# Group 0 in two halves at the start of a graph-attention and expert kernel, with VectorE normalising it

## The chip, the cores and the metric

The kernel runs on one core of a Trainium2 chip. The metric is the device time of one execution in microseconds. Before the change it is 263.54 us (median of 3 runs, 262.68 to 263.66).

## The reference

64 graphs of 128 nodes with 128 features each go through one graph-attention layer and one layer of routed experts, all in fp32.

```
xn   = layernorm(x)                                    # (x - mean) / sqrt(var + 1e-5), per node
q, k, v = relu(xn @ Wq + bq), relu(xn @ Wk + bk), relu(xn @ Wv + bv)
att  = softmax((q @ k.T) * adj - 9e15 * (1 - adj))     # per graph, 128 x 128
x1   = x + relu((att @ v) @ Wo + bo)
xl   = layernorm(x1)
w    = top-2 of 8 experts per graph, from mean(xl) @ Wr + br, with capacity and softmax
y    = sum over the 2 experts of w * (gelu(xl @ W1[e] + b1[e]) @ W2[e] + b2[e])
out  = x1 + layernorm(y + xl) * gamma + beta
```

Only the first two lines of this, for the first group of graphs, are touched by the change.

## The kernel before

The 64 graphs are worked on in 16 groups of 4 (G = 4). A tile of a group is 128 partitions (the nodes) by 512 columns (4 graphs of 128 features). The program is written by hand for each engine: every engine has its own list of instructions in a fixed order, and semaphores tie the lists together. There is no planner.

The attention stage is a software pipeline over steps s = 0, 1, 2, ... In step s TensorE (PE) transposes the normalised input of group s into `bank_t` and projects it to q, k and v (L979 to L999), does the scores and the product of v with Wo for group s - 1, and the attention product for group s - 2. After 16 steps come the routing and then the experts' stage, which the change leaves alone.

What a group needs before PE can take it up is a chain over four engines. SyncE (SP) loads x of the group into `x_res` and the adjacency into `adj_sb` (`load_x` L262, `load_adj` L276). VectorE (DVE) takes the statistics per graph (`bn_stats` at L629 in `x_stats`) and turns them into mean and variance (`bn_aggr` L715). GpSimd (POOL) computes the inverse root (`norms`, L383: `ln_var` L390, `neg_mean` L392, a power of -0.5 into `rstd` L395) and the normalised input `xn`, one instruction per graph (`normalise`, L374, instruction at L378). PE transposes the four graphs (L934), ScalarE (ACT) copies the transpose from PSUM into `xnT` (L511), and PE projects it with three matmuls of 512 columns (L984). ACT adds the bias and applies relu (L475). All of that is done for whole groups.

At the beginning the order is as follows. SP issues x of group 0, x of group 1, the adjacency of groups 0 and 1, then x of groups 2 and 3 (each after the group two before it has landed), then Wo and bo. POOL sets up constants and then issues the loads of Wq, Wk and Wv itself (L371, one semaphore for the three). ACT issues four small loads of bias rows. PE warms up with nine matmuls of ones (`keep_busy`, L917, `WARM[0]` = 9; a fp32 matmul counts as two PE instructions), then transposes the bias rows into `bank_t` (L927), and DVE copies them out as columns (`bias_columns`, L613, before its step -1 goes on). The biases are needed by ACT's relu. DVE starts its steps at s = -3 and POOL at s = -2, so that group 0 and group 1 run through the same code as the others.

## Time and profile before

| | |
|---|---|
| time, median of 3 runs | 263.54 us (262.68 to 263.66) |
| time of the profiled execution | 262.93 us |
| its span, first to last instruction | 261.1 us |
| granted TensorE clock, mean over the span | 0.968 |
| busy share of the span | PE 94%, DVE 79%, ACT 67%, POOL 66% |
| attention stage, from PE's first transpose of group 0 | from 8.8 us on |
| routing | about 125 to 133 us |
| experts' stage | about 133 us to the end |

The span is read as three stages one after the other. The change is in the first 15 us of it. PE is busy from 1.24 us on, but until 7.6 us with the matmuls of ones alone.

### The profile page before, as it was taken

How to read it: one execution, taken by the hardware profiler on the slowest of the kernel's cores; microseconds unless marked ns; L12 is line 12 of the kernel's file. 1: busy time of each engine (PE TensorE's matmuls, PEld its weight loads, DVE VectorE, ACT ScalarE, POOL GpSimd, SP SyncE). 2: the span in 40 equal slices, each digit the busy share in tenths (PEclk: the TensorE clock that was granted, in tenths of full speed). 3: DMA queues.
4: the chain of work that ended last, by engine and by line, in shares of the span. 5: the costliest groups of instructions: out<-in, count | busy, mean ns of one | idle time of the engine just before them, and what ended most of it. 6: DMA issues, size and time to landing. Idle time of an engine off the chain costs nothing.

```text
span 261.1 us, 6700 instructions
## 1 busy us (share of the span) xinstructions
PE 245.5 (94%) x1774; PEld 213.7 (82%) x1774; DVE 205.1 (79%) x883; ACT 175.5 (67%) x556; POOL 172.8 (66%) x312
## 2 busy tenths in 40 slices
PE   8799999999999999979699999999999999999980
PEld 6467777777777777758469999999999999999980
DVE  3355878988888877786731699999999999999995
ACT  1368989989999999982353666666666666666640
POOL 6886499899999999648010555566655566655553
PEclk9999999999999999999856999999999999999997
DMA  6733323443332222482125676766767776877412
GB/s 199 188 107 77 111 80 98 147 126 118 123 121 82 84 80 84 158 243 76 49 82 176 207 227 210 230 224 193 216 204 235 239 233 204 237 229 222 115 36 80
DMA packets 50331, 40.15 MB, mean 154 GB/s; under 512 B 3691, under 2 KB 45766, under 8 KB 50294
## 3 DMA queue, kind: packets, MB, share of 16 engines
q1 hardware_dynamic: 48000, 35.77, 43.5%
q10 hardware_dynamic: 2198, 3.75, 5.3%
q8 instruction: 16, 0.26, 0.5%
q0 software_dynamic: 96, 0.20, 0.2%
q14 instruction: 21, 0.17, 0.2%
HBM read 14.90 MB, written 4.23 MB: 73 GB/s over the span
## 4 chain that ended last, share of the span: by engine, by line
PE 77%; DVE 7%; POOL 6%; issue 3%; ACT 3%; DMA 1%; POOLq 0%; SPq 0%; DVEq 0%; ACTq 0%
PE bank_q L1066 6%; PE bank_k L1066 6%; PE bank_p L1066 6%; PE bank_v L1077 6%; PE bank_w L1077 5%; PE bank_y L1066 5%; PE bank_t L1077 5%; PE bank_s L1077 5%; PE bank_q L984 4%; PE bank_v L984 4%; PE bank_k L984 4%; PE bank_w L942 4%; PE bank_s L942 4%; PE bank_y L942 4%; PE bank_p L934 4%
## 5 line engine op out<-in xcount | busy, mean ns | idle before, releaser
L862 DVE SCALAR_TENSOR_TENSOR x_res<-xl_res,rstd,x_res 128x128 f32<-128x128 f32 x64 | 35.8, 594 | 1.0 <-POOL rstd L443 0.8
L440 POOL TENSOR_SCALAR z_var<-mv 128x2 f32<-128x2 f32 (+1 forms) x33 | 6.5, 196 | 43.0 <-DVE mv L847 43.0
L395 POOL TENSOR_TENSOR rstd<-ln_var,neg_half 128x8 f32<-128x8 f32 (+1 forms) x21 | 28.3, 1349 | 0.0
L378 POOL TENSOR_SCALAR xn<-x_res,neg_mean,rstd 128x128 f32<-128x128 f32 x64 | 27.7, 448 | 0.5
L432 POOL TENSOR_TENSOR x_res<-x_res,beta_bc 128x512 f32<-128x512 f32 x16 | 21.6, 1350 | 9.3 <-DVE w_bc L807 9.3
L378 POOL TENSOR_SCALAR xl<-x_res,neg_mean,rstd 128x128 f32<-128x128 f32 x60 | 26.0, 447 | 1.6
L587 ACT ACTIVATE hT<-bank_k,w_pick 128x128 f32<-128x128 f32 x64 | 18.3, 368 | 13.2 <-PE bank_k L1066 13.2
L428 POOL TENSOR_TENSOR xl_res<-xl_res,b2bc 128x512 f32<-128x512 f32 x15 | 20.3, 1357 | 9.1 <-DMA b2bc<-bias_scratch 9.1
L587 ACT ACTIVATE hT<-bank_q,w_pick 128x128 f32<-128x128 f32 x64 | 18.2, 368 | 11.9 <-PE bank_q L1066 11.9
L587 ACT ACTIVATE hT<-bank_y,w_pick 128x128 f32<-128x128 f32 x64 | 18.3, 368 | 10.7 <-PE bank_y L1066 10.7
L587 ACT ACTIVATE hT<-bank_p,w_pick 128x128 f32<-128x128 f32 x64 | 18.3, 368 | 10.2 <-PE bank_p L1066 10.2
L443 POOL TENSOR_TENSOR rstd<-z_var,neg_half 128x2 f32<-128x2 f32 (+1 forms) x33 | 23.0, 697 | 2.7
L484 ACT ACTIVATE prob<-score,neg_max 128x128 f32<-128x128 f32 x64 | 24.8, 390 | 0.0
L853 DVE SCALAR_TENSOR_TENSOR xl_res<-xl_res,mv,gamma_bc 128x128 f32<-128x128 f32 x64 | 22.8, 356 | 0.0
L494 ACT ACTIVATE bank_y<-bank_y,rden 128x128 f32<-128x128 f32 x64 | 17.9, 354 | 1.5 <-PE bank_y L942 1.5
L1066 PE MATMUL bank_q<-xlT_res,w_pick 128*128 128x128 f32 x128 | 17.9, 285 | 0.4 <-ACT w_pick L575 0.4
L942 PE MATMUL bank_y<-vw,probT 128*128 128x128 f32 x128 | 17.1, 276 | 1.1 <-DVE x_res L668 1.1
L841 DVE BATCH_NORM_STATS2 stats<-xl_res 128x6 f32<-128x128 f32 x64 | 18.1, 282 | 0.0
L1066 PE MATMUL bank_k<-xlT_res,w_pick 128*128 128x128 f32 x128 | 17.9, 285 | 0.0
L1066 PE MATMUL bank_p<-xlT_res,w_pick 128*128 128x128 f32 x128 | 17.8, 284 | 0.0
L942 PEld LDWEIGHTS bank_y<-vw,probT 128*128 128x128 f32 x128 | 15.7, 192 | 2.5 <-ACT probT L518 1.4
L942 PE MATMUL bank_w<-wo_sb,vT 128*128 128x128 f32 x128 | 17.1, 277 | 0.3 <-ACT vT L475 0.3
(131 smaller groups left out, 677.6 us busy)
## 6 DMA issues: line engine op xcount, KB each, us to landing
w_pick<-w_sb SPq DMA_DIRECT2D x124, 129.0 KB, 2.7
x_res<-in_x SPq DMA_DIRECT2D x16, 256.0 KB, 3.6
adj_sb<-in_adj SPq DMA_DIRECT2D x16, 256.0 KB, 3.2
xl_res<-xl SPq DMA_DIRECT2D x16, 256.0 KB, 2.3
out<-x_res SPq DMA_DIRECT2D x15, 256.0 KB, 3.1
b2bc<-bias_scratch ACTq DMA_DIRECT2D x14, 256.0 KB, 3.6
w_sb<-in_L_ffn_W SPq DMA_DIRECT2D x1, 1024.0 KB, 5.7
b2bc<-bias_scratch SPq DMA_DIRECT2D x1, 256.0 KB, 3.5
```

Of the source, the lines that this page charges most:

```text
L378: op = nc.gpsimd.tensor_scalar(dst[:, j * D:(j + 1) * D], graph(x_res, g * G + j), neg_mean[:, par, at:at + 1], rstd[:, par, at:at + 1], A ...
L395: nc.gpsimd.tensor_tensor(rstd[:, par, lo:hi], ln_var[:, par, lo:hi], neg_half[:, lo:hi], ALU.pow).then_inc(ln_ready, 1)
L432: nc.gpsimd.tensor_tensor(by_graph(group(x_res, g)), by_graph(group(x_res, g)), repeat(beta_bc[:, :], G), ALU.add).then_inc(shifted, 1)
L443: nc.gpsimd.tensor_tensor(rstd[:, par, cut], z_var[:, par, cut], neg_half[:, cut], ALU.pow).then_inc(z_rstd_ready, 1)
L484: last = nc.scalar.activation(prob[:, j * P:(j + 1) * P], score[:, j * P:(j + 1) * P], ACT.Exp, scale=-1.0, bias=neg_max[:, par, j:j + 1], ...
L587: last = nc.scalar.activation(hT[:, j, at:at + P], h_banks[j][:, at:at + P], ACT.Gelu, bias=w1_pick[:, b % PICKS, k, FF + f:FF + f + 1])
L853: vec.scalar_tensor_tensor(graph(xl_res, b), graph(xl_res, b), mv[:, b // G % 2, b % G, 0:1], gamma_bc[:, :], ALU.subtract, ALU.mult).then ...
L862: vec.scalar_tensor_tensor(graph(x_res, b), graph(xl_res, b), rstd[:, b // G % 2, b % G:b % G + 1], graph(x_res, b), ALU.mult, ALU.add).th ...
L942: op = nc.tensor.matmul(dst[:, cut], left[:, cut], right[:, cut] if right.shape[-1] == GD else right, start=True, stop=True)
L984: nc.tensor.matmul(dst[:, :], w[:, :], xnT[:, :], start=True, stop=True).then_inc(done, 1)
L1066: op = nc.tensor.matmul(h_banks[j][:, at:at + P], w1_pick[:, b % PICKS, k, f * P:(f + 1) * P], graph(xlT_res, b), start=True, stop=True)
L1077: op = nc.tensor.matmul(y_banks[j][:, k * D:(k + 1) * D], hT[:, j, (k * FC + f) * P:(k * FC + f + 1) * P], w2_sb[:, bass.ds(at[k] + f * D, ...
```

## The change

- Loads. SP issues x of group 0 as two loads of two graphs each (semaphores `first_x` and `x_in[0]`), then x of group 1, the adjacency of group 0, Wo and bo, x of group 2, the adjacency of group 1, x of group 3. Wq, Wk and Wv are issued from ACT's queue with a semaphore each, Wq and Wk ahead of the small bias rows and Wv between them; POOL issues no loads any more.
- Group 0 goes through statistics, mean and variance, inverse root, normalising, transposes, copy and projections in halves of two graphs. POOL takes the two inverse roots (`first_norms`, without `neg_mean`); DVE normalises both halves itself with (x - mean) * rstd.
- Group 1 is normalised by both: graphs 0 and 1 by DVE, graphs 2 and 3 by POOL.
- PE's warm-up has five matmuls of ones in place of nine. The transpose of the bias rows moves between group 0's projections and goes to another PSUM bank (`bank_y`), and DVE's copies of it stand after the statistics of group 1.
- DVE's and POOL's steps start at s = 0; what the steps before did for groups 0 to 2 is written out ahead of them.

```diff
-WARM = (9, 11, 1, 1, 0)
+WARM = (5, 11, 1, 1, 0)
@@ sync
-            load_x(0)
-            load_adj(0)
-            load_x(1)
+            half = G // 2
+            for lo, landed in ((0, first_x), (half, x_in[0])):
+                sp.dma_start(x_res[:, lo * D:(lo + half) * D].rearrange("p (g n) -> p g n", g=half),
+                             x_v[:, lo:lo + half, :]).then_inc(landed, 16)
+            sp.dma_start(by_graph(group(x_res, 1)), x_v[:, G:2 * G, :]).then_inc(x_in[1], 16)
+            sp.dma_start(by_graph(adj_sb[:, 0, :]), adj_v[:, 0:G, :]).then_inc(adj_in[0], 16)
             sp.dma_start(wo_sb[:, :], Wo).then_inc(wo_in, 16)
             sp.dma_start(bo_bc[:, :], bo.unsqueeze(0).broadcast_to([P, D])).then_inc(wo_in, 16)
+            sp.wait_ge(x_in[0], 16)
+            sp.dma_start(by_graph(group(x_res, 2)), x_v[:, 2 * G:3 * G, :]).then_inc(x_in[0], 16)
+            sp.dma_start(by_graph(adj_sb[:, 1, :]), adj_v[:, G:2 * G, :]).then_inc(adj_in[1], 16)
+            sp.wait_ge(x_in[1], 16)
+            sp.dma_start(by_graph(group(x_res, 3)), x_v[:, 3 * G:4 * G, :]).then_inc(x_in[1], 16)
@@ gpsimd
-            for dst, src in ((wq_sb, Wq), (wk_sb, Wk), (wv_sb, Wv)):
-                pool.dma_start(dst[:, :], src).then_inc(qkv_w_in, 16)
...
-                    normalise(xn[:, (c + 1) % 2, :], g, (c + 1) % 2, 0, xn_ready)
+                    normalise(xn[:, (c + 1) % 2, :], g, (c + 1) % 2, 0, xn_ready,
+                              range(G // 2, G) if g == 1 else range(G))
...
+            def first_norms(cut, mv_ready, var_ready, ready):
+                pool.wait_ge(mv_ready, 1)
+                nc.gpsimd.tensor_scalar(ln_var[:, 0, cut], mv[:, 0, cut, 1], LN_EPS, 1.0,
+                                        ALU.add, ALU.mult).then_inc(var_ready, 1)
+                pool.wait_ge(var_ready, 1)
+                nc.gpsimd.tensor_tensor(rstd[:, 0, cut], ln_var[:, 0, cut], neg_half[:, cut],
+                                        ALU.pow).then_inc(ready, 1)
+
             pool.wait_ge(const_ready, 3)
-            for s in range(-2, GROUPS + 3):
+            first_norms(slice(0, G // 2), first_mv, first_var, first_rstd)
+            first_norms(slice(G // 2, G), ln_mv_ready, ln_var_ready, ln_ready)
+            norms(-1)
+            for s in range(0, GROUPS + 3):
                 step(0, s)
@@ scalar
+            act.dma_start(wq_sb[:, :], Wq).then_inc(q_w_in, 16)
+            act.dma_start(wk_sb[:, :], Wk).then_inc(k_w_in, 16)
             for n, src in enumerate((bq, bk, bv)):
                 act.dma_start(bias_rows[n:n + 1, :], src.unsqueeze(0)).then_inc(rows_in, 16)
+            act.dma_start(wv_sb[:, :], Wv).then_inc(v_w_in, 16)
...
-                if live(g):
+                if g == 0:
+                    act.wait_ge(first_T, 1)
+                    nc.scalar.activation(xnT[:, 0:GD // 2], b_t[:, 0:GD // 2],
+                                         ACT.Copy).then_inc(first_xnT, 1)
+                    act.wait_ge(xnT_in_psum, 1)
+                    nc.scalar.activation(xnT[:, GD // 2:GD], b_t[:, GD // 2:GD],
+                                         ACT.Copy).then_inc(xnT_ready, 1)
+                elif live(g):
@@ vector (stats_of: bn_stats per graph; mean_var: bn_aggr per graph)
+            def normalise(g, graphs, done):
+                for j in graphs:
+                    op = nc.vector.tensor_scalar(
+                        xn[:, g % 2, j * D:(j + 1) * D], graph(x_res, g * G + j),
+                        mv[:, g % 2, j, 0:1], rstd[:, g % 2, j:j + 1], ALU.subtract, ALU.mult)
+                op.then_inc(done, 1)
+
+            low, high = range(G // 2), range(G // 2, G)
+            dve.wait_ge(first_x, 16)
+            stats_of(0, low, first_stats)
+            dve.wait_ge(first_stats, 1)
+            mean_var(0, low, first_mv)
+            dve.wait_ge(x_in[0], 16)
+            stats_of(0, high, stats1_done)
+            dve.wait_ge(stats1_done, 1)
+            mean_var(0, high, ln_mv_ready)
+            dve.wait_ge(first_rstd, 1)
+            dve.wait_ge(first_mv, 1)
+            normalise(0, low, first_xn)
+            dve.wait_ge(x_in[1], 16)
+            stats_of(1, low, None)
+            dve.wait_ge(ln_ready, 1)
+            normalise(0, high, xn_ready)
+            stats_of(1, high, stats1_done)
+            dve.wait_ge(stats1_done, 2)
+            mean_var(1, range(G), ln_mv_ready)
+            bias_columns()
+            dve.wait_ge(ln_ready, 2)
+            normalise(1, low, half_xn)
+            dve.wait_ge(x_in[0], 16 * 2)
+            dve.wait_ge(ln_mv_ready, 1)
+            stats_of(2, range(G), stats1_done)
+
+            run_steps(dve, step, 0, 6, 12, GROUPS + 5)
@@ tensor
-            pe.wait_ge(rows_in, 16 * 4)
-            nc.tensor.transpose(b_t[:, 0:NROWS], bias_rows[:, :],
-                                ident[0:NROWS, 0:NROWS]).then_inc(cols_in_psum, 1)
-            pe.wait_ge(cols_ready, 2)
-            pe.wait_ge(qkv_w_in, 16 * 3)
...
+                pe.wait_ge(first_xn, 1)
+                halves(0, first_T)
+                pe.wait_ge(q_w_in, 16)
+                pe.wait_ge(first_xnT, 1)
+                half_of(wq_sb, b_q, 0)
+                pe.wait_ge(xn_ready, 1)
+                halves(half, xnT_in_psum)
+                pe.wait_ge(k_w_in, 16)
+                half_of(wk_sb, b_k, 0)
+                pe.wait_ge(v_w_in, 16)
+                half_of(wv_sb, b_v, 0)
+                pe.wait_ge(rows_in, 16 * 4)
+                nc.tensor.transpose(b_y[:, 0:NROWS], bias_rows[:, :],
+                                    ident[0:NROWS, 0:NROWS]).then_inc(cols_in_psum, 1)
+                pe.wait_ge(xnT_ready, 1)
+                half_of(wq_sb, b_q, half).then_inc(q_in_psum, 1)
+                half_of(wk_sb, b_k, half).then_inc(k_in_psum, 1)
+                half_of(wv_sb, b_v, half).then_inc(v_in_psum, 1)
...
                 if live(g):
                     pe.wait_ge(xn_ready, g + 1)
+                    if g == 1:
+                        pe.wait_ge(half_xn, 1)
```

Here `halves` transposes two graphs of `xn` into their half of `bank_t`, and `half_of` is one matmul of 256 columns.

## Rows read from the trace of the kernel before

**Rows 1.** The page, chain that ended last: shares of the span by engine.
```profile
PE 77%; DVE 7%; POOL 6%; issue 3%; ACT 3%; DMA 1%; POOLq 0%; SPq 0%; DVEq 0%; ACTq 0%
```

**Rows 2.** The chain that ended last, 0 to 30 us: start us, us, what.
```profile
1.23 3.48 DMA x_res<-in_x
...
19.37 1.16 PE bank_w L942 x8
```

**Rows 3.** The timeline, 0 to 20 us: start, us, engine, line, operation, idle before.
```profile
1.24 6.35 PE L920 MATMUL bank_p<-ones 128*128 128x256 f32 x18 [1.24 <-POOL neg_half L364]
...
3.69 0.87 DVE L629 BATCH_NORM_STATS2 stats<-x_res 128x6 f32<-128x128 f32 x4 [3.69 <-DMA x_res<-in_x]
4.73 0.38 DVE L715 BATCH_NORM_AGGREGATE mv<-stats 128x2 f32<-128x6 f32 x4 [0.17 <-DMA x_res<-in_x]
...
5.29 0.20 POOL L390 TENSOR_SCALAR ln_var<-mv 128x4 f32<-128x4 f32 x1 [1.81 <-DVE mv L715]
...
5.73 1.05 POOL L395 TENSOR_TENSOR rstd<-ln_var,neg_half 128x4 f32<-128x4 f32 x1
6.89 1.74 POOL L378 TENSOR_SCALAR xn<-x_res,neg_mean,rstd 128x128 f32<-128x128 f32 x4
7.52 0.23 PE L927 MATMUL bank_t<-ident,bias_rows 19*128 19x19 f32 x1
...
8.77 0.63 PE L934 MATMUL bank_t<-ident,xn 128*128 128x128 f32 x4 [1.02 <-POOL xn L378]
...
9.44 0.60 ACT L511 ACTIVATE xnT<-bank_t 128x512 f32<-128x512 f32 x1 [7.42 <-PE bank_t L934]
...
10.09 1.12 PE L984 MATMUL bank_q<-xnT,wq_sb 128*128 128x512 f32 x2 [0.69 <-ACT xnT L511]
...
11.05 1.02 PE L984 MATMUL bank_k<-xnT,wk_sb 128*128 128x512 f32 x2
...
11.25 0.69 ACT L475 ACTIVATE qT<-bank_q,bias_cols 128x512 f32<-128x512 f32 x1 [1.22 <-PE bank_q L984]
...
12.77 0.60 PE L934 MATMUL bank_t<-ident,xn 128*128 128x128 f32 x4
...
13.21 1.06 PE L942 MATMUL bank_s<-kT,qT 128*128 128x128 f32 x8
...
17.57 0.60 PE L934 MATMUL bank_t<-ident,xn 128*128 128x128 f32 x4
```

**Rows 4.** Line 920's matmuls that run in 4:5 and in 6:7 us: duration min/median/max.
```profile
L920 PE MATMUL bank_p<-ones x4: 634/634/634, 3.5 to 4.8; 128*128 128x256 f32 x4
...
L920 PE MATMUL bank_p<-ones x7: 379/379/413, 5.7 to 7.0; 128*128 128x256 f32 x7
```

**Rows 5.** Windows around the routing: stretch, PE busy, granted clock, DMA share, GB/s.
```profile
127.00:128.00 1.00, 0.54 (x6) 1.00 0.00 0
128.00:129.00 1.00, 0.62 (x2) 0.80 0.00 0
...
137.00:138.00 1.00, 1.00 (x6) 0.50 0.15 33
```

**Rows 6.** Transfers: a window with line 920 alone, and Wv's issue with us to landing.
```profile
2.50:3.00 0.50, 0.50 (x2) 0.41 (x2) 1.00 1.09 330
...
wv_sb<-in_L_gnn_Wv POOLq DMA_DIRECT2D x1, 64.0 KB, 4.7
```

**Rows 7.** Three lines' instructions: duration ns min/median/max, first and last start, forms.
```profile
L443 POOL TENSOR_TENSOR rstd<-z_var,neg_half x33: 547/706/715, 147.7 to 258.1; 128x2 f32<-128x2 f32 x31, 128x1 f32<-128x1 f32 x2
...
L732 DVE TENSOR_SCALAR xl<-x_res,neg_mean,rstd x4: 343/345/346, 123.9 to 124.7; 128x128 f32<-128x128 f32 x4
...
L862 DVE SCALAR_TENSOR_TENSOR x_res<-xl_res,rstd,x_res x64: 318/342/1089, 150.2 to 258.8; 128x128 f32<-128x128 f32 x64
```

**Rows 8.** The timeline of DVE and of POOL, 200 to 204 us.
```profile
202.88 1.17 DVE L862 SCALAR_TENSOR_TENSOR x_res<-xl_res,rstd,x_res 128x128 f32<-128x128 f32 x2
...
202.26 1.38 POOL L428 TENSOR_TENSOR xl_res<-xl_res,b2bc 128x512 f32<-128x512 f32 x1
```

More of the change, by code:

```diff
@@ L179, in build @@
         x_in = [sem(f"x_in{n}") for n in range(2)]
+        q_w_in, k_w_in, v_w_in = sem("q_w_in"), sem("k_w_in"), sem("v_w_in")
         adj_in = [sem(f"adj_in{n}") for n in range(2)]
-        qkv_w_in, wo_in, rows_in, late_w_in, w1_in, w2_in = (
-            sem(n) for n in ("qkv_w_in", "wo_in", "rows_in", "late_w_in", "w1_in", "w2_in"))
+        wo_in, rows_in, late_w_in, w1_in, w2_in = (
+            sem(n) for n in ("wo_in", "rows_in", "late_w_in", "w1_in", "w2_in"))
+        first_x, first_stats, first_mv, first_var, first_rstd = (
+            sem(n) for n in ("first_x", "first_stats", "first_mv", "first_var", "first_rstd"))
+        first_xn, first_T, first_xnT, half_xn = (
+            sem(n) for n in ("first_xn", "first_T", "first_xnT", "half_xn"))
         zeroed, ident_ready, const_ready = sem("zeroed"), sem("ident_ready"), sem("const_ready")
@@ L370, in _, with normalise @@
                                     channel_multiplier=1).then_inc(ident_ready, 1)
-            for dst, src in ((wq_sb, Wq), (wk_sb, Wk), (wv_sb, Wv)):
-                pool.dma_start(dst[:, :], src).then_inc(qkv_w_in, 16)
-            def normalise(dst, g, par, ln, ready):
-                for j in range(G):
+            def normalise(dst, g, par, ln, ready, graphs=range(G)):
+                for j in graphs:
                     at = ln * G + j
@@ L615, in bias_columns @@
                 dve.wait_ge(cols_in_psum, 1)
-                nc.vector.tensor_copy(bias_cols[:, :], b_t[:, 0:3]).then_inc(cols_ready, 1)
+                nc.vector.tensor_copy(bias_cols[:, :], b_y[:, 0:3]).then_inc(cols_ready, 1)
                 nc.vector.tensor_copy(w1v[:, :, FF:W1C],
-                                      b_t[:, 3:NROWS].rearrange("p (e c) -> p e c", e=E)
+                                      b_y[:, 3:NROWS].rearrange("p (e c) -> p e c", e=E)
                                       ).then_inc(cols_ready, 1)
@@ L678, in step @@
                 draining = isinstance(s, int) and s >= GROUPS
-                if isinstance(s, int) and s == -1:
-                    bias_columns()
                 g = s - 1
@@ L700, in step @@
                     out_stats(s - 3)
-                if s >= 0 and live(s + 3):
+                if live(s + 3):
                     dve.wait_ge(ln_mv_ready, s + 2)
@@ L704, in step @@
                     dve.wait_ge(x_in[odd], 16 * (i + (c + 3) // 2 + 1))
-                if s >= 0:
-                    x_stats(range(G))
+                x_stats(range(G))
                 if live(s + 2):
@@ L716, in step @@
                     op.then_inc(ln_mv_ready, 1)
-                if s < 0:
-                    x_stats(range(G))
                 if not draining or is_last(s - 2, GROUPS):
@@ L741, in step, with stats_of, mean_var @@
                     out_stats(s - 2)
-            run_steps(dve, step, -3, 6, 12, GROUPS + 5)
+            def stats_of(g, graphs, done):
+                for j in graphs:
+                    op = nc.vector.bn_stats(stats[:, g % 2, j, :], graph(x_res, g * G + j))
+                if done is not None:
+                    op.then_inc(done, 1)
+            def mean_var(g, graphs, done):
+                for j in graphs:
+                    op = nc.vector.bn_aggr(mv[:, g % 2, j, :], stats[:, g % 2, j, :])
+                op.then_inc(done, 1)
+            def normalise(g, graphs, done):
+                for j in graphs:
+                    op = nc.vector.tensor_scalar(
+                        xn[:, g % 2, j * D:(j + 1) * D], graph(x_res, g * G + j),
+                        mv[:, g % 2, j, 0:1], rstd[:, g % 2, j:j + 1], ALU.subtract, ALU.mult)
+                op.then_inc(done, 1)
+            low, high = range(G // 2), range(G // 2, G)
[24 more added lines that the diff above has]
+            run_steps(dve, step, 0, 6, 12, GROUPS + 5)
             count = [0]
@@ L945, in products, with first_projections, halves, half_of @@
                 op.then_inc(done, 1)
+            def first_projections():
+                half = G // 2
+                def halves(lo, done):
+                    for j in range(lo, lo + half):
+                        op = nc.tensor.transpose(b_t[:, j * P:(j + 1) * P],
+                                                 xn[:, 0, j * P:(j + 1) * P], ident[:, :])
+                    op.then_inc(done, 1)
+                def half_of(w, dst, lo):
+                    cols = slice(lo * P, (lo + half) * P)
+                    return nc.tensor.matmul(dst[:, cols], w[:, :], xnT[:, cols], start=True,
+                                            stop=True)
+                pe.wait_ge(first_xn, 1)
[16 more added lines that the diff above has]
+                half_of(wv_sb, b_v, half).then_inc(v_in_psum, 1)
             def step(i, c):
@@ L949, in step @@
                 g = s
-                if live(g):
+                if g == 0:
+                    first_projections()
+                elif live(g):
                     pe.wait_ge(xn_ready, g + 1)
+                    if g == 1:
+                        pe.wait_ge(half_xn, 1)
                     wait(pe, xnT_ready, g)
@@ L979, in project @@
                 def project(w, dst, done, free):
-                    if live(s):
+                    if live(s) and s > 0:
                         pe.wait_ge(xnT_ready, s + 1)
```

## The prediction

> **What bounds the kernel now.** I read the page's chain first: PE holds 77% of the span [rows 1], so what comes late at the beginning is hardly caught up later, since PE has few holes to catch up in. Then the chain and the timeline of the first 20 us. There PE does nothing useful until 8.77 us: it waits for x of group 0, statistics, root and normalising. The chain goes through a landing: x of group 1, issued at 1.23 and landed at 4.71 [rows 2], because DVE's list waits for it before group 0's `bn_aggr` at 4.73; group 0's own statistics began at 3.69 [rows 3]. Then come `ln_var` (5.29), the root (5.73, 1.05 us), four normalising instructions on POOL (6.89, 1.74 us), four transposes (8.77), a copy (9.44, 0.60 us) and the projections from 10.09 on. Group 1's transposes stand at 12.77, right behind group 0's v, then group 0's scores at 13.21 and group 2's transposes at 17.57 [rows 3]. The first hole of PE after that ends with the product at 19.37 [rows 2], which waits for ACT's v of group 1. The change is worth what these marks (12.77, 17.57, 19.37) come earlier, not what group 0's first transposes do.
>
> **The change part by part.** I take times from the span's start.
>
> Landing of the first half. A whole load was in use 3.69 us after the start. Half of it is 128 KB less, at 330 GB/s 0.40 us: 3.29. Wq now goes out at the same moment on another queue; if its 64 KB come in between, 0.20 more: 3.49 [rows 3, 6]. No gain at all would be 3.69. I take 3.4. The second half is 0.4 later and hidden behind the first half's statistics.
>
> Statistics and root of two graphs. Four `bn_stats` took 0.87 and four `bn_aggr` 0.38, with 0.17 between; two take about 0.48 and 0.23 by the spacing in these groups, which makes 4.28. From there 0.18 to POOL, 0.20 for `ln_var` and 0.09 to the next instruction [rows 3]: 4.75. A root of two columns takes 0.71 [rows 7], against 1.05 for four, and `neg_mean`, which stood between, goes: 5.46.
>
> Normalising on DVE. The instruction is shown once, four of line 732 at 0.345 with starts 0.26 apart [rows 7]; two take 0.61, so 5.50 to 6.11. POOL took 1.74 for four. PE answers 0.14 later as it did at 8.77: first transposes at 6.25.
>
> First half on PE. Two transposes 0.41 with their tail, copy of 256 columns (0.30 if the 0.60 of 512 columns scales, 0.60 if nothing does; 0.43 taken, since a part of it is fixed), then half of q at 7.18. A projection of 512 columns holds PE for 0.86 (11.05 to 12.77 is two of them [rows 3]), a half 0.43. Meanwhile POOL makes the second root (5.50 to 6.50), DVE does two `bn_stats` of group 1 and the second normalising (6.55 to 7.16). That is before PE is through with the half of q at 7.61, so from there PE's list counts: two transposes 0.22, halves of k and v 0.86, the bias rows some 0.1 of PE, then three halves 1.29. The copy of the second half (0.43) is hidden behind the halves of k and v. End of v: 10.1, against 12.77 before. This is 2.7 us, but it is not the gain.
>
> What is late next: group 1's normalised input. DVE ends its statistics at 8.11, POOL takes 0.18 + 0.44 + 1.02 as before to 9.75 and normalises two graphs (0.88, starting 0.14 later) until 10.77; DVE's two are done at 10.41. PE transposes group 1 at 10.91 in place of 12.77: 1.86 earlier, with PE idle for 0.8 before it. ACT's k is there (relu of q from 9.4, 0.69, k behind it) at 10.7. The bias columns are on DVE at about 9.0 to 9.25, in a hole.
>
> The unknown in it: DVE and POOL normalise group 1 side by side. No row of before shows line 732's instruction beside POOL. The nearest is line 862, which goes from 318 to 1089 ns with a median of 342, so most of it is untouched [rows 7]; the timeline shows where it is not: at 202.88 two of them take 1.17 us because POOL's 1.38 us instruction from 202.26 ends first [rows 8]. A gain from standing side by side is excluded, since the work is the same. So the price lies between 0 and DVE's whole 0.61 put behind or ahead of POOL's 0.88. DVE is ready 0.1 earlier, so I take half, 0.3: transposes of group 1 at 11.2, a gain of 1.55. The Trainium skill, "SBUF — State Buffer", section "Who interferes with whom", says that VectorE and GpSimd share one port pair under an exclusive lock, and counts a tensor-with-scalars instruction among those that can take it, so the second to issue waits for the whole of the first. By that rule the sum would be a gain of 1.25 in place of 1.55. Line 862's 1089 ns agree with a lock of that kind; for this instruction no run here shows it.
>
> Group 2. DVE now takes statistics of groups 2 and 3 after normalising, eight `bn_stats` (1.7 us by twice the row) and four `bn_aggr`, from 10.4 to 12.4. POOL's root and normalising take 1.60 from `ln_var` to `xn` and 1.74 [rows 3], so group 2 is ready at about 16.0. PE, 1.55 early, would want it at 17.57 - 1.55 = 16.0. It just meets; half a us late here would be covered, since PE waits for ACT's v until 19.37 anyway.
>
> Loads and queues. SP's list has x of group 2 earlier and the adjacency of group 1 later; the latter is needed some 10 us after issue. The bias rows and Wv go out at some 2.6 to 3.4 us. Wv took 4.7 us to land when the queues were full [rows 6]: 8.1 at worst, and v's half wants it at 8.3. Cost nothing; without that cover PE and DVE's `bias_columns`, and with it group 1's normalising queued behind, wait us for us. POOL is freed of three issues, which stood in its idle time: nothing. Warm-up: nine matmuls kept PE busy from 1.24 to 7.59, each instruction 634 ns long before about 5.7 us and 379 ns after [rows 3, 4]: PE starts at the lower of its levels and is raised 4.5 us after its first matmul, though the column of the granted clock reads 1.00 throughout. Five matmuls (ten instructions, 0.43 us from start to start as the four from 3.5 to 4.8 are) end at 5.5, and the transposes come at 6.25. Cost taken as nothing, see the third rival.
>
> Sum: 1.55 us, handed on from group 1's transposes through the scores and the product at 19.37 to the end, since all loads behind it wait for work that moves along. The profiled execution would go from 262.93 (span 261.1 and 1.8 around it) to 261.4. It ran 0.6 under the median; from the median, 263.54 - 1.55 = 262.0.
>
> **Rivals.**
>
> 1. Two engines in each other's way. The port price is full (0.6), and DVE's instructions are those that wait; statistics of group 2 then start at 11.3, group 2 is ready at 16.9 in place of 17.57 wanted before, of which PE's old wait before 19.37 covers 0.47. Gain 0.6 to 1.2, 262.6. For it line 862's longest, against it that DVE is ready first. The rule of the lock named above belongs here; it has this chance.
>
> 2. Nothing reaches the end: the early groups are short of something that doesn't move (landing of x of groups 2 and 3, or DVE's chain between the scores and group 3), and the 1.5 us turn into a wait before 30 us. For it that the chain is on DVE and ACT for pieces of 20 to 33 us, against it that these pieces start from PE's scores. 263.4.
>
> 3. Slower: the clock. PE's activity now ends 2 us sooner and is thin until 8 us. If PE isn't raised by then, every PE instruction of the first projections takes double: from 6.25 the list is 0.22 + 0.43 + 0.22 + 0.86 + 0.1 + 1.29 = 3.1 us, so v ends at 13.2 and not 10.1, and group 1's transposes no longer come before 12.77. From there each us of work at the lower level costs half of it: low until 16 us makes 2 us. The point from which it decides is a rise later than some 12 us. That PE can stay low while it works is shown after the routing: busy 0.54 at 127, the clock falls to 0.5 (1.2 GHz) by 129 and still stands there at 137:138 with PE busy throughout [rows 5]. Against it: in this trace PE was raised at about the time at which the tenth of these instructions ended, so that the eight that go ran after the rise. 265.
>
> 4. More: the first half lands at 3.2, the copy takes 0.35 and the port costs nothing: 2.2 to 2.5, 261.2.
>
> **How the numbers follow.** Forecast 0.48, rival 1 0.24, rival 2 0.11, rival 3 0.10, rival 4 0.07. A measurement of this kernel can tell about 0.5%, 1.3 us, from no change. A gain of 1.55 is only just over it: of the forecast (261.6 to 262.5 by itself) I count 0.40 as faster and 0.08 as the same, of rival 1 0.04 and 0.20, rival 2 is the same, rival 4 faster; rival 3 gives 0.02 to the same. Faster 0.51, same 0.41, slower 0.08. The range leaves out the greater part of rivals 3 and some of 4: 261.1 to 263.6.
>
> **What would show it.** In the changed kernel: first statistics at 3.3 to 3.5 and first transposes near 6.25 (if later than 6.7, the halves are wrong). Group 1's transposes at 10.9 to 11.4 and PE idle before them; if there is no idle time, PE's own list was the bound. Line-732-like instructions on DVE longer than 0.35 or POOL's longer than 0.45 beside each other show the port. Matmuls of a half at twice 0.43 after 6 us show rival 3. The product at 19.37 should stand at 17.8; if it does and the end moved less, the loss is later and the forecast is wrong in what it calls handed on.

## The result and the profile after

In its first six executions the changed kernel took 260.88 us (260.36 to 261.4) against 263.13 for six of the kernel before: ratio 0.991, 95% interval 0.9893 to 0.9927, a gain of 2.25 us where 1.55 was forecast. It is just under the low end of the range. Fifteen later executions were more spread, 260.3 to 263.6, beside medians of 263.31 and 263.41 for the kernel before; the median of all 21 is 261.4. Ratios leave out executions over 1.5% above the fastest of their kernel; there is one, of 265.48 us in experiment 4. So there are two things to explain: why the gain was larger than forecast, and why it is not always there.

The profiled execution took 261.18 us (span 259.4) against 262.93 (261.1) before. Its timeline of the first 18 us, beside [rows 3]; columns as there:

```profile
1.23 3.97 PE L993 MATMUL bank_p<-ones 128*128 128x256 f32 x10 [1.23 <-POOL neg_half L378]
...
3.51 0.49 DVE L774 BATCH_NORM_STATS2 stats<-x_res 128x6 f32<-128x128 f32 x2 [3.51 <-DMA x_res<-in_x]
...
5.49 0.60 DVE L785 TENSOR_SCALAR xn<-x_res,mv,rstd 128x128 f32<-128x128 f32 x2 [0.56 <-POOL rstd L438]
...
6.24 0.41 PE L1021 MATMUL bank_t<-ident,xn 128*128 128x128 f32 x2 [1.04 <-DVE xn L785]
...
7.21 0.67 PE L1027 MATMUL bank_q<-xnT,wq_sb 128*128 128x256 f32 x2 [0.57 <-ACT xnT L537]
...
7.58 0.38 DVE L780 BATCH_NORM_AGGREGATE mv<-stats 128x2 f32<-128x6 f32 x4
...
8.05 0.20 POOL L402 TENSOR_SCALAR ln_var<-mv 128x4 f32<-128x4 f32 x1 [1.53 <-DVE mv L780]
...
8.48 1.02 POOL L407 TENSOR_TENSOR rstd<-ln_var,neg_half 128x4 f32<-128x4 f32 x1
...
9.54 0.67 DVE L785 TENSOR_SCALAR xn<-x_res,mv,rstd 128x128 f32<-128x128 f32 x2
...
9.61 0.96 POOL L390 TENSOR_SCALAR xn<-x_res,neg_mean,rstd 128x128 f32<-128x128 f32 x2
...
10.02 0.59 PE L1027 MATMUL bank_v<-xnT,wv_sb 128*128 128x256 f32 x2
...
10.63 0.66 PE L1002 MATMUL bank_t<-ident,xn 128*128 128x128 f32 x4
...
15.64 0.60 PE L1002 MATMUL bank_t<-ident,xn 128*128 128x128 f32 x4
...
17.45 1.16 PE L1010 MATMUL bank_w<-wo_sb,vT 128*128 128x128 f32 x8 [0.31 <-ACT vT L502]
```

Group 1's transposes stand at 10.63 in place of 12.77, group 2's at 15.64 in place of 17.57, the product at 17.45 in place of 19.37. The first matmul of the experts' stage (its start is used as a mark below) starts at 131.19, before at 133.29. So 2.1 us gained by 11 us are still there at 131. The line of the kernel after, then of the kernel before:

```profile
131.19 2.05 PE L1172 MATMUL bank_q<-xlT_res,w_pick 128*128 128x128 f32 x8 [0.42 <-ACT w_pick L609]
```

```profile
133.29 2.05 PE L1066 MATMUL bank_q<-xlT_res,w_pick 128*128 128x128 f32 x8 [0.42 <-ACT w_pick L575]
```

Of those 2.1 the profiled execution shows 1.75 at the end. The rest lies in PE's clock. After the routing PE is at its lower level (1.2 GHz, granted clock 0.50) and is raised in the middle of the experts' work. Windows of the kernel after, then of the kernel before: stretch, PE busy, granted clock, DMA share, GB/s.

```profile
139.00:140.00 1.00, 1.00 (x7) 0.50 0.31 123
140.00:141.00 1.00, 1.00 (x7) 0.54 0.79 282
141.00:142.00 1.00, 1.00 (x11) 1.00 0.92 312
```

```profile
141.00:142.00 1.00, 1.00 (x7) 0.50 0.46 149
142.00:143.00 1.00, 1.00 (x10) 0.87 0.88 260
```

The rise comes at 140.92 after and at 142.26 before, 1.34 earlier and not 2.10. While PE is low it does half the work, so each us between the experts' start and the rise costs half a us, and the time should be a constant plus half the sum of start and rise. It is: in 17 of 18 profiled executions of all kernels of this study the time less that half sum is 125.10 to 125.18 (125.51 in the other, experiment 6). From start to rise it takes 7.7 to 10.7 us, and differs between executions of one kernel: 7.85, 8.42, 8.52, 9.74 and 10.55 in the five traces of the changed one. That alone spreads the time by 1.4 us, so the experiments are read at the marks first. It is not the stretch at the lower level that varies freely: the granted clock stood at 0.50 for 13.65 us in fifteen of the 18 traces and for 17.07 us in three. What varies more is where it fell, 3.1 to 6.5 us before the experts' start. Nor is the rise independent of the beginning: counted from the last rise there, it came after 129.71, 133.12 or 136.53 us in all 18, and nowhere between.

The shares of the chain that ended last are nearly those of before [rows 1], so PE still bounds the kernel:

```profile
PE 78%; DVE 7%; POOL 5%; issue 4%; ACT 3%; DMA 1%; POOLq 0%; DVEq 0%; ACTq 0%
```

### The profile page after: what moved, and what is told of

It reads as the page before. It is cut to its first block, busy times and chain, and to the rows that moved or that the text cites. A ratio compares the mean times of both kernels' runs of the same rounds, so it can differ in the third digit from the quotient of the medians.

```text
span 259.4 us, 6699 instructions
## 1 busy us (share of the span) xinstructions
PE 243.8 (94%) x1772; PEld 213.1 (82%) x1772; DVE 207.2 (80%) x889; ACT 175.7 (68%) x557; POOL 169.4 (65%) x304
## 4 chain that ended last, share of the span: by engine, by line
PE 78%; DVE 7%; POOL 5%; issue 4%; ACT 3%; DMA 1%; POOLq 0%; DVEq 0%; ACTq 0%
PE bank_q L1172 6%; PE bank_k L1172 6%; PE bank_p L1172 6%; PE bank_v L1183 6%; PE bank_w L1183 6%; PE bank_y L1172 6%; PE bank_t L1183 5%; PE bank_s L1183 5%; PE bank_w L1010 4%; PE bank_s L1010 4%; PE bank_y L1010 4%; PE bank_p L1002 4%; PE bank_v L1090 4%; PE bank_q L1090 4%; PE bank_k L1090 4%
## 5 line engine op out<-in xcount | busy, mean ns | idle before, releaser
L407 POOL TENSOR_TENSOR rstd<-ln_var,neg_half 128x8 f32<-128x8 f32 (+1 forms) x20 | 27.3, 1365 | 0.0
L390 POOL TENSOR_SCALAR xn<-x_res,neg_mean,rstd 128x128 f32<-128x128 f32 x58 | 25.4, 453 | 0.4
L1183 PE MATMUL bank_v<-w_sb,hT 128*128 x128 | 17.7, 283 | 0.0
```

What stands on the lines that cost most here:

```text
L390: op = nc.gpsimd.tensor_scalar(dst[:, j * D:(j + 1) * D], graph(x_res, g * G + j), neg_mean[:, par, at:at + 1], rstd[:, par, at:at + 1], A ...
L407: nc.gpsimd.tensor_tensor(rstd[:, par, lo:hi], ln_var[:, par, lo:hi], neg_half[:, lo:hi], ALU.pow).then_inc(ln_ready, 1)
L1183: op = nc.tensor.matmul(y_banks[j][:, k * D:(k + 1) * D], hT[:, j, (k * FC + f) * P:(k * FC + f + 1) * P], w2_sb[:, bass.ds(at[k] + f * D, ...
```

## The experiments

The theory was that the end follows group 1's transposes, and that these came 0.57 earlier than forecast because DVE and POOL hardly hinder each other. The rivals: the end follows something else that the change moved (the loads, group 0's own start); the two engines do hinder each other, and something else gained; PE's level decides.

**1. Group 1 by POOL alone** (`e3_g1_pool`).

```diff
-                              range(G // 2, G) if g == 1 else range(G))
+                              range(G))
-            normalise(1, low, half_xn)
```

> The changed kernel with group 1 normalised by POOL alone (four instructions), DVE's two left out of it. Theory A (the end follows group 1's transposes, and these follow the normalising of group 1): POOL begins at 9.6 as in the changed kernel and needs 1.75 instead of 0.96, so group 1's transposes stand at 11.4 instead of 10.63, the product that waits for v of group 1 at 18.2 instead of 17.45, and the time is 0.8 us over the changed kernel's 260.9, at 261.7. Theory B (what counts is how early PE begins its first projections): the projections begin at 7.2 as before, the time stays at 260.9.

Its timeline, POOL and PE:

```profile
9.73 1.76 POOL L390 TENSOR_SCALAR xn<-x_res,neg_mean,rstd 128x128 f32<-128x128 f32 x4
...
11.54 0.66 PE L1001 MATMUL bank_t<-ident,xn 128*128 128x128 f32 x4 [0.81 <-POOL xn L390]
```

Group 0 ran as in the changed kernel (first transposes 6.35), group 1's transposes came 0.91 later (0.77 was forecast), the experts' start 0.75 later (131.94). Median 262.03 (260.76 to 263.55), ratio 0.9968 (0.9943 to 0.9992). The theory holds: with group 0 as early as ever, the mark that moves is group 1's, and the end goes with it. By the marks, sharing group 1 is worth 0.75 to 0.91 of the 2.1 us.

**2. The port by itself: DVE normalises all of group 1, POOL the same four graphs into a spare tile** (`e7_both_g1`).

```diff
+                    if g == 1:
+                        normalise(xl[:, 1, :], g, 1, 0, half_xn)
+                    else:
+                        normalise(xn[:, (c + 1) % 2, :], g, (c + 1) % 2, 0, xn_ready)
-            normalise(1, low, half_xn)
+            normalise(1, range(G), xn_ready)
```

> A price of DVE and POOL normalising side by side: DVE normalises all four graphs of group 1, and beside it POOL normalises the same four into a tile that nobody needs yet (work added, no result changed). If the two don't hinder each other: DVE's four take 1.12 us from 9.54, group 1's transposes stand at 10.75, time 260.9 to 261.1. If one has to wait for the whole of the other's instruction each time (as line 862 of the kernel before, 1089 ns): the eight instructions go in turn, 4 x 0.26 + 4 x 0.44 = 2.8 us, transposes at 12.2 to 12.5, time 262.5. From the pair in the changed kernel (409 ns and 518 ns at the most, against 345 and 450 alone) I expect near the first: 1.2 to 1.5 us, transposes at 10.8 to 11.1.

The two engines side by side:

```profile
9.62 1.17 DVE L787 TENSOR_SCALAR xn<-x_res,mv,rstd 128x128 f32<-128x128 f32 x4
...
9.69 1.87 POOL L390 TENSOR_SCALAR xl<-x_res,neg_mean,rstd 128x128 f32<-128x128 f32 x4
```

Four on DVE alone take 1.11 (experiment 7), four on POOL 1.74 [rows 3]. Side by side 0.06 and 0.13 are added, in instructions of 409 against 340 ns and 518 against 452. A lock for whole instructions would have added at least one instruction of the other. Group 1's transposes 10.85, median 260.95, ratio 0.9902 (0.9877 to 0.9927). The price is there and is a quarter of what was taken.

**3. Nine warm-up matmuls, and two** (`e1_warm9`, `e2_warm2`).

```diff
-WARM = (5, 11, 1, 1, 0)
+WARM = (9, 11, 1, 1, 0)      # e1_warm9
+WARM = (2, 11, 1, 1, 0)      # e2_warm2
```

> The changed kernel with nine warm-up matmuls as before the change. They end at 7.1 to 7.5, over 1 us after the first half of group 0 is normalised. Theory A: PE's list then ends later than group 1's input, v of group 0 at 11.3 to 11.6, group 1's transposes right behind it instead of 10.63, time 0.7 to 0.9 over the changed kernel: 261.7. If PE's level had cost the changed kernel something in its first projections, this one would get that back and be the same or faster: 260.9 or less.

> The changed kernel with two warm-up matmuls, which end at 3.0. Rival 3 of the prediction with its price: if PE is not raised, matmuls of a half hold PE 0.86 instead of 0.43 and the list of the first projections takes 6.2 instead of 3.1 us, group 1's transposes at 12.5 to 13.5, and more is lost as long as the level stays low: 263 to 264.5, no gain over the kernel before or a loss. If the level doesn't depend on the warm-up: 260.9.

With nine, the warm-up holds the first transposes until 6.67 (0.43 later), group 1's at 10.87 (11.3 to 11.6 were forecast), the experts' start at 131.61; median 261.89 (261.32 to 262.27), ratio 0.9951 (0.9934 to 0.9969). The median is 1.0 us over that of the changed kernel's first six (0.7 to 0.9 was forecast), but the marks moved by 0.24 and 0.42 alone. With two:

```profile
7.49 1.19 PE L1027 MATMUL bank_q<-xnT,wq_sb 128*128 128x256 f32 x2 [0.56 <-ACT xnT L537]
...
8.90 1.06 PE L1027 MATMUL bank_k<-xnT,wk_sb 128*128 128x256 f32 x2
...
11.89 0.60 PE L1027 MATMUL bank_k<-xnT,wk_sb 128*128 128x256 f32 x2
12.33 0.59 PE L1027 MATMUL bank_v<-xnT,wv_sb 128*128 128x256 f32 x2
12.76 0.60 PE L1002 MATMUL bank_t<-ident,xn 128*128 128x128 f32 x4
```

The halves of q and k take twice their time until about 11.8, and group 1's transposes stand at 12.76, where they stood before the change (12.77). Median 263.02, ratio 0.9995 (0.9982 to 1.0009): the whole gain is gone. That is the mechanism of the third rival, brought about by the shorter warm-up.

**4. The weights on POOL's queue again, and on ACT's behind the bias rows** (`e4_w_pool`, `e11_w_late`).

```diff
+            for dst, src, landed in ((wq_sb, Wq, q_w_in), (wk_sb, Wk, k_w_in), (wv_sb, Wv, v_w_in)):
+                pool.dma_start(dst[:, :], src).then_inc(landed, 16)      # e4_w_pool
-            act.dma_start(wq_sb[:, :], Wq).then_inc(q_w_in, 16)         # both; e11: after the bias rows
```

> The changed kernel with Wq, Wk and Wv issued by POOL's queue again, with their three semaphores. Theory A: the loads are not on the path (Wv would land at 7.7 as in the kernel before and is wanted at 8.4), time 260.9, and the first half of x lands up to 0.2 earlier, since Wq's 64 KB go out later: group 1's transposes 0 to 0.2 earlier. If the move of the weights is what brought the gain: Wq late at 7.2, transposes of group 1 later by what it is late, up to 1 us.

> The changed kernel with the weights still on ACT's queue, but behind all bias rows (Wq issued at 2.2 instead of 0.8). If Wq and Wk, moving at the same time as the first half of x, are what puts its landing at 3.51 where it was 2.83 with the weights on POOL's queue: statistics start at 2.8 to 2.9 and group 1's transposes stand at 10.0, time 0.6 under the changed kernel. If it was POOL's queue as such: 3.5 and 10.6, the same time. If Wq lands later than wanted (6.5): up to 0.5 of it is lost.

First statistics and group 1's transposes with the weights on POOL's queue:

```profile
2.83 0.49 DVE L773 BATCH_NORM_STATS2 stats<-x_res 128x6 f32<-128x128 f32 x2 [2.83 <-DMA x_res<-in_x]
...
10.00 0.65 PE L1001 MATMUL bank_t<-ident,xn 128*128 128x128 f32 x4
...
11.15 0.87 DVE L662 BATCH_NORM_STATS2 stats<-x_res 128x6 f32<-128x128 f32 x4 [0.73 <-DMA x_res<-in_x]
```

The first half of x is in use at 2.83 (2.94 in the other) and not at 3.51: Wq and Wk beside it cost it 0.6 to 0.7, where the prediction took 0.1. It is the moment of issue that counts and not the queue: Wq goes out at 0.76 in the changed kernel, at 1.63 on POOL's queue and at 2.26 behind the bias rows. With the weights on POOL's queue group 1's transposes and the experts' start are 0.63 earlier (10.00 and 130.56; at most 0.2 was forecast), although group 3's statistics (11.15) now wait for their x. But the median, 260.95 (ratio 0.9918, 0.989 to 0.9946), is that of the changed kernel; in the profiled execution the rise came 10.5 us after the experts' start in place of 9.7. The kernel of the other form was worse: eight of its twelve executions lie at 261.2 to 261.8, the others at 263.48, 263.56, 264.85 and 265.48 (ratio 0.9948, 0.9916 to 0.9981, without the last). Its fastest, 261.23, is 0.9 over the fastest of the changed kernel beside it, where 0.6 under the changed kernel was forecast. In its trace, of 263.48, PE was low in the first projections:

```profile
5.67 0.66 PE L1021 MATMUL bank_t<-ident,xn 128*128 128x128 f32 x2
...
6.90 1.19 PE L1027 MATMUL bank_q<-xnT,wq_sb 128*128 128x256 f32 x2 [0.57 <-ACT xnT L537]
...
12.19 0.60 PE L1002 MATMUL bank_t<-ident,xn 128*128 128x128 f32 x4
```

So five warm-ups, too, can lose the level.

**5. The next step: bias rows in PE's hole, group 1's root in halves, DVE normalises all of group 1** (`e8_next`).

```diff
-            norms(-1)
+            for g, ready in ((0, (first_mv, first_var, first_rstd)), (1, (low_mv, low_var, low_rstd))):
+                first_norms(g, slice(0, G // 2), *ready, 1)
+                first_norms(g, slice(G // 2, G), ln_mv_ready, ln_var_ready, ln_ready, g + 1)
```

> The changed kernel with three moves where it waits: the bias rows are transposed in PE's hole behind group 0's first transposes (and loaded ahead of Wv), group 1's root is made in halves, and DVE normalises all of group 1. By theory A: group 1's input at 10.05 and its transposes at 10.2 in place of 10.63; the scores behind them then wait for k of group 0, which comes at 10.8, so they stand at 10.9 in place of 11.2 and the time is 0.3 lower: 260.6. If the bias rows have not landed by 6.5, PE waits for them and the gain is gone or becomes a loss of as much.

Median 260.79 (260.08 to 261.78), ratio 0.9901 (0.9877 to 0.9926), no better than the changed kernel. Its trace, of 261.78, had the lower level until about 10.7 (half of q 1.19, k 1.06) and group 1's transposes at 11.94. What the step is worth at the higher level it doesn't show.

**6. x of group 0 as one load** (`e5_one_load`).

```diff
-            for lo, landed in ((0, first_x), (half, x_in[0])):
...
+            sp.dma_start(by_graph(group(x_res, 0)), x_v[:, 0:G, :]).then_inc(x_in[0], 16)
```

> The changed kernel with x of group 0 as one load of 256 KB again, everything behind it still in halves. The statistics start when all has landed, 3.7 in place of 3.5: 0.2 later throughout, group 1's transposes at 10.8, time 261.1. If the two loads were worth the 0.4 us that half the bytes take at 330 GB/s: 261.3.

Statistics began at 4.33, 0.82 later than in halves (0.40 was forecast for half a load's bytes), and the first transposes at 7.06. But group 1's came 2.2 later, at 12.86, and the median is 262.79, ratio 0.9987 (0.9967 to 1.0007). Windows of PE tell why; columns as above:

```profile
6.00:7.00 1.00, 0.00 (x0) 1.00 0.69 152
7.00:8.00 1.00, 0.41 (x2) 1.00 1.01 285
8.00:9.00 1.00, 0.97 (x4) 0.65 0.98 293
9.00:10.00 1.00, 1.00 (x4) 0.50 0.37 110
```

PE had nothing from 5.4 to 7.06, and at 8 to 9 the granted clock falls to 0.50 and stays there until 11.7. Here the level is lost after it had been raised: the last instruction of the warm-up took 380 ns.

**7. The kernel before, with group 0 normalised by DVE** (`e6_g0_dve`).

```diff
+                    for j in range(G):
+                        op = nc.vector.tensor_scalar(
+                            xn[:, 0, j * D:(j + 1) * D], graph(x_res, j),
+                            neg_mean[:, 0, j:j + 1], rstd[:, 0, j:j + 1], ALU.add, ALU.mult)
```

> The kernel before with one part of the change alone: DVE normalises group 0, in whole, all else as before. Group 0's input is ready at 7.95 instead of 8.63 and PE's first transposes stand near 8.3 instead of 8.77. Theory A: group 1 is still normalised by POOL until 12.5, since its mean and variance wait for x of group 2 until 8.7; its transposes stay at 12.7 and the time falls by 0.1 at most from 263.1. Theory B: 0.5 less, 262.6.

```profile
8.13 0.63 PE L941 MATMUL bank_t<-ident,xn 128*128 128x128 f32 x4 [0.72 <-DMA wv_sb<-in_L_gnn_Wv]
...
9.36 0.38 DVE L722 BATCH_NORM_AGGREGATE mv<-stats 128x2 f32<-128x6 f32 x4 [1.41 <-DMA x_res<-in_x]
...
13.26 0.66 PE L941 MATMUL bank_t<-ident,xn 128*128 128x128 f32 x4 [0.97 <-POOL xn L378]
```

Median 262.85, ratio 0.999 (0.9972 to 1.0007). The four instructions take 1.11 on DVE in place of 1.74 on POOL, but the first transposes then wait for Wv, and group 1's for its mean and variance, which stand in DVE's list behind the wait for x of group 2. They came at 13.26 and not at the 12.7 of the forecast, and the experts' start at 133.72 is 0.43 behind the kernel before. This part of the change alone is worth nothing. That the written-out order, which takes group 1's `bn_aggr` out of that wait, makes it worth something follows from these waits; no run has that order alone.

**8. The changed kernel again, and three single executions of it** (`a_again`, `a_look1`, `a_look2`, `a_look3`; no edit).

> The changed kernel again, beside the next three, for its spread and a second trace of its start. If the level of PE in the first projections differs between executions (as the trace with one load and the trace with the early bias rows show: halves of a projection at 0.86 instead of 0.43), this trace has either group 1's transposes at 10.6 as before, or at 12 with slow halves; the times spread from 260.3 to 262. If its start is always at the high level: transposes at 10.6 and a spread that comes only from where the level rises again after the routing, 260.3 to 261.4.

> The changed kernel once more, one trace and one time. If the times of 263.4 to 263.6 that some executions of it took come from PE's lower level in the first projections, a trace shows one of two forms: halves of a projection at 0.43 us, group 1's transposes at 10.6 to 10.8 and a time of 260.3 to 262; or halves at 0.86, transposes at 11.9 to 12.4 and a time of 261.7 to 263.6. A trace with the halves at 0.43 and a time over 262.5 would speak against it: the spread would then come from the end of the span.

> The changed kernel, a second trace and time, with the same two forms as in the look before: halves at 0.43 us, group 1's transposes at 10.6 to 10.8 and 260.3 to 262; or halves at 0.86, transposes at 11.9 to 12.4 and 261.7 to 263.6. A time over 262.5 with the halves at 0.43 would speak against PE's level as the cause.

> The changed kernel, a third trace and time, with the same two forms as in the two looks before: halves at 0.43 us, group 1's transposes at 10.6 to 10.8 and 260.3 to 262; or halves at 0.86, transposes at 11.9 to 12.4 and 261.7 to 263.6. Two forms among the three traces, with the times in the same order, would show the cause; three of one form leave it open.

The twelve of the first: three at 260.3 to 260.8, six at 261.6 to 262.3, three at 263.4 to 263.6 (median 261.96, ratio 0.9952, 0.9924 to 0.998). The single executions took 260.5, 263.5 and 260.9. Timelines of PE in the first and the second of them:

```profile
1.23 4.63 PE L993 MATMUL bank_p<-ones 128*128 128x256 f32 x10 [1.23 <-POOL neg_half L378]
6.32 0.41 PE L1021 MATMUL bank_t<-ident,xn 128*128 128x128 f32 x2 [0.46 <-DVE xn L785]
7.30 0.67 PE L1027 MATMUL bank_q<-xnT,wq_sb 128*128 128x256 f32 x2 [0.57 <-ACT xnT L537]
...
8.02 0.60 PE L1027 MATMUL bank_k<-xnT,wk_sb 128*128 128x256 f32 x2
...
10.71 0.66 PE L1002 MATMUL bank_t<-ident,xn 128*128 128x128 f32 x4
```

```profile
1.23 4.63 PE L993 MATMUL bank_p<-ones 128*128 128x256 f32 x10 [1.23 <-POOL neg_half L378]
6.29 0.66 PE L1021 MATMUL bank_t<-ident,xn 128*128 128x128 f32 x2 [0.43 <-DVE xn L785]
7.52 1.19 PE L1027 MATMUL bank_q<-xnT,wq_sb 128*128 128x256 f32 x2 [0.57 <-ACT xnT L537]
...
8.93 1.06 PE L1027 MATMUL bank_k<-xnT,wk_sb 128*128 128x256 f32 x2
...
12.26 0.60 PE L1002 MATMUL bank_t<-ident,xn 128*128 128x128 f32 x4
```

Up to 6.3 the two are the same, and in both all ten instructions of the warm-up took 634 ns or more. Then one is at the higher level and the other at the lower until about 10.5, and group 1's transposes are 1.55 apart. The experts start at 131.40 and 133.11, the rise stands at 139.25 and 143.66: half the sums differ by 3.06, the times by 3.0. Of the 3.06, 1.71 is the later start; the other 1.35 is that the rise came 10.55 and not 7.85 us after it. At the experts' start the low form has 0.18 of the 2.10 us left (133.11 against 133.29 before). So PE's level, at both places, makes this execution one of 263.5. That those at 263.39 to 263.56 are like it is likely, since they have its mean granted clock, 0.957; no trace shows their beginning. The group at 262 can be high with a late rise (experiment 2's trace is such a one, 261.8, also 0.957) or low with an early one (experiment 5's, 261.78, 0.967). By the same sign the executions of 261.64 and 261.70, at 0.957, go with experiment 2's; the four from 261.94 to 262.29, at 0.960 to 0.966, stay open.

**9. The holes filled: six warm-ups, and one matmul of ones behind the first transposes** (`e10_fill`, and `e10_again`, the same kernel).

```diff
-WARM = (5, 11, 1, 1, 0)
+WARM = (6, 11, 1, 1, 0)
...
+                keep_busy(b_p, 1)
```

> The changed kernel with PE kept at work through its holes: six warm-up matmuls instead of five, and one more behind group 0's first transposes (0.43 of work in a hole of 0.55). If PE's level is lost in some executions of the changed kernel: none here, group 1's transposes at 10.6 to 10.9, median 0 to 0.5 under the changed kernel beside it. If the level is not at stake: the same as the changed kernel, or up to 0.2 more for the work added.

> The kernel with six warm-ups and one more matmul in PE's hole, timed once more. If PE's level is what spreads the times of the changed kernel and the filled holes hold it in every execution, no time over 262 is to be seen and the trace has halves at 0.43 us; the median is 260.6 to 261.3. If times of 263 come as before, the holes are not what lowers the level, or the spread has another source.

Twelve executions lie at 260.3 to 261.66, none at 262 or above, where the changed kernel has nine of 21 above 261.66. Medians 260.99 and 261.26, ratios 0.9912 (0.9881 to 0.9943) and 0.991 (0.9879 to 0.9941). Both traces have halves of 0.60 to 0.70 and group 1's transposes at 10.73 and 10.75. In the first of the two the rise of the level fell into the added warm-up matmul: its second instruction, the twelfth, took 494 ns after eleven of 634 or more. In the other it came just behind, at about 6.6: all twelve took 634 or more, and the added matmul in the hole already ran at 382. Whether the longer warm-up or the matmul in the hole holds the level, no run separates.

**10. All together** (`e9_best`): weights on POOL's queue, x of groups 2 and 3 ahead of the adjacency, experiment 5's steps, the filler in the hole.

```diff
+            load_half(2 * G, x_in[0])
+            load_half(2 * G + half, x_in[0])
+            load_half(3 * G, x_in[1])
+            load_half(3 * G + half, x_in[1])
...
+                keep_busy(b_p, 1)
+                pe.wait_ge(rows_in, 16 * 4)
+                nc.tensor.transpose(b_y[:, 0:NROWS], bias_rows[:, :],
```

> Everything together that the traces point to: weights on POOL's queue, x of groups 1 to 3 ahead of the adjacency (their loads wait for nothing any more), bias rows in PE's hole and one more warm-up matmul behind them, group 1's root in halves and DVE normalising all of group 1. Statistics from 2.85, group 1's transposes at 9.5, the scores behind them, which wait for k of group 0, at 10.1 in place of 11.2, and group 2's input no longer late behind the landing of x of group 3: 1.0 under the changed kernel, 259.9. If the adjacency or the bias rows come late now: no gain.

```profile
3.02 0.49 DVE L778 BATCH_NORM_STATS2 stats<-x_res 128x6 f32<-128x128 f32 x2 [3.02 <-DMA x_res<-in_x]
...
8.97 1.00 DVE L789 TENSOR_SCALAR xn<-x_res,mv,rstd 128x128 f32<-128x128 f32 x2
9.02 0.62 POOL L429 TENSOR_SCALAR neg_mask<-adj_sb 128x512 f32<-128x512 f32 x1
...
10.02 0.66 PE L1013 MATMUL bank_t<-ident,xn 128*128 128x128 f32 x4 [0.24 <-DVE xn L789]
```

Median 259.75 (259.28 to 260.95), ratio 0.9871 (0.9837 to 0.9905): 3.6 us under the kernel before and faster than the changed one beside it (experiment 8). Group 1's transposes stand at 10.02 (9.5 was forecast), the experts' start at 130.55. They still wait for DVE, because one instruction beside POOL's mask took 749 ns.

## Why the prediction was partly right

The mechanism was right, and the range of 261.1 to 263.6 missed 260.88 by the size of its terms. Of the 1.12 us between the forecast 262.0 and 260.88, 0.41 is the kernel before, at 263.54 in three executions and at 263.13 in six. The other 0.70 is gain, 2.25 in place of 1.55, and 0.57 of that is one term, group 1's chain.

- **Where the gain is read.** Right: it is what group 1's transposes come earlier (experiment 1), not what group 0's do, and it is handed on: 2.14 at 10.63, 1.93 at group 2's, 1.92 at the product, 2.10 at the experts' start.
- **Landing, statistics, root, DVE's normalising.** Right: first half in use at 3.51 (3.4 forecast), normalising 5.49 to 6.09 (5.50 to 6.11), transposes 6.24 (6.25). But within the landing the weights beside it cost 0.6 to 0.7 and not up to 0.2, and a half load gained 0.82 and not 0.40; the two errors cancelled, which is luck.
- **PE's own list.** Too short: its last half started at 10.02 and was through 0.43 later, at 10.45, not at 10.1; by the starts, the second transposes and the bias rows came 0.07 to 0.09 later than PE's spacing says, and q's second half took 0.54 in place of 0.43. The copy was no part of it (0.38 for the 0.43 taken). So PE stood idle for 0.18 before group 1, not 0.8, and the two limits are now nearly level: in two of the later traces (10.76 and 10.75) group 1's transposes stand right behind PE's own list.
- **The step that failed in size: group 1's chain.** Forecast 10.91 without a port price and 11.2 with 0.3; measured 10.63. Statistics ended at 7.96 and not 8.11, `ln_var` began 0.09 behind them and not 0.18, PE answered 0.06 behind POOL and not 0.14: these make 0.32. The port cost 0.08 on POOL's two (0.96 against 0.88) and 0.07 on DVE's. The rule of the lock in the Trainium skill, "SBUF — State Buffer", section "Who interferes with whom", to which a rival was given, does not show in this pair: experiment 2 measured 0.13 where it asks for whole instructions. Line 862's 1089 ns [rows 7] and the 749 ns of experiment 10 show that other pairs do wait. Rival 4 had this gain (2.2 to 2.5) and a port that costs next to nothing, but not for all of its reasons: the first half was in use at 3.51 and not at 3.2.
- **Group 2, loads, queues.** Right that they hide: group 2's `xn` was ready at 15.4 and taken at 15.64; Wv landed in 3.7 us, before its half wanted it.
- **The clock, costed at nothing.** This is the step that failed in kind. The time of the rise was taken from one trace (about 5.7 us [rows 4]) as if it were a property of the kernel. In these traces it falls in the warm-up at about 4.4 (changed kernel, first profile), in its added matmul at about 6.3 or just behind (experiment 9) or not within it at all (the four later traces of the changed kernel). The Trainium skill says the same in "TensorE: Matmul & The Clock Gate", section "Part 1: The HAM clock gate (the "warmup" mystery)": the number of matmuls at the lower level changes between runs of one kernel. The traces agree: seven instructions of 601 ns or more in the first profile of the changed kernel, all ten of the warm-up in its four later ones. With five matmuls PE has run out of them at 5.2 to 5.9, and holes of 0.4 to 1.0 and 0.57 follow, and one of the five traces then has the low form. The third rival's price was too high all the same: it counted a rise later than 12 us and 265; the low form ends at 10.5 to 11.8 in these traces and costs about the gain, with the experts' start at 132.78 to 133.65 against 133.29 before. In the first six executions it cost nothing.
- **From the marks to the end.** The prediction handed the gain on us for us. The end also takes half of what the rise after the routing moves by, and from the experts' start that rise differs by 2.7 us between executions of this one kernel.

What sets the moment of either rise, no run here shows; the three distances between the two say only that they are tied.

## What to carry to other kernels

A stage's first tile may come much earlier without gain; look for the next tile's chain, and price it term by term, the small answers between engines too, since together they were as large as the disputed contention. A warm-up that is shortened must still cover the latest rise seen in several executions, and perhaps the holes behind it (experiment 9 filled both at once); one trace shows one draw. Where a clock's rise further down spreads the time, compare kernels at the marks ahead of it.

## What the runs showed of the hardware

- VectorE's normalising instruction (128x128, two column scalars) beside GpSimd's of the same form: 409 ns at most against 340, GpSimd's 518 against 452 (experiment 2). Beside GpSimd's 128x512 mask of 618 ns, one took 749 (experiment 10).
- A load of 128 KB issued on SP's queue at 0.72 us was in use at 3.51 with two loads of 64 KB issued on ACT's queue from 0.76 on; with these issued from 1.63 on POOL's queue it was at 2.83, and from 2.26 on ACT's at 2.94 (experiment 4).
- The granted clock of the records reads 1.00 from the start until it first changes, also where every matmul takes 634 ns in place of 379: at the beginning the level is read from the durations.
- A level once raised fell again after PE had stood idle for 1.6 us and worked thinly behind it (busy 0.41 of a microsecond, experiment 6).
- After the routing the granted clock stood at 0.50 for 13.65 us in fifteen traces and for 17.07 us in three.
